# Edge tiles of a block padded to pairs with one addition for two, x loaded back one part per round, unused attention steps on 256 different rows

**Profiler page.** One profiled execution on the slowest core, in us unless ns is written; L12 is line 12 of the kernel. 1 busy time (PEld: TensorE's weight loads), 2 busy tenths in 40 slices (PEclk: granted clock), 3 DMA queues, 4 the chain that ended last, 5 costly groups with the idle time before them and its releaser, 6 DMA issues. The chain is left out here.

```text
span 5648.9 us, 100156 instructions
## 1 busy us (share of the span) xinstructions
PE 4028.8 (71%) x20273; PEld 3270.2 (58%) x20274; DVE 3753.3 (66%) x11373; ACT 2061.3 (36%) x5999; POOL 3373.3 (60%) x3366
## 2 busy tenths in 40 slices
PE   0114665888888888879886777777777777774598
PEld 0112223666666666767675666666666666663498
DVE  8995444777767677776445666666666666663576
ACT  2210000424333342435453444444444444442454
POOL 0213776777777777775005777777777777774300
PEclk9555556989989898999896777677767777775799
DMA  2103555666666666665116666666666666668100
GB/s 76 40 28 83 156 155 155 185 177 189 189 178 194 172 198 174 195 185 155 44 48 180 157 157 158 156 157 156 158 155 157 158 156 157 155 153 84 43 20 26
DMA packets 547568, 780.39 MB, mean 138 GB/s; under 512 B 198308, under 2 KB 414731, under 8 KB 547143
## 3 DMA queue, kind: packets, MB, share of 16 engines
q0 software_dynamic: 184064, 544.81, 36.5%
q1 hardware_dynamic: 363204, 232.08, 16.8%
HBM read 731.35 MB, written 38.76 MB: 136 GB/s over the span
## 5 line engine op out<-in xcount | busy, mean ns | idle before, releaser
L2012 POOL DMA_INDIRECT att_gathered<-rows_dram,att_cols x1664 | 1633.4, 982 | 583.8 <-issue 395.0
L1010 POOL DMA_INDIRECT near_rows<-xn_dram,first_nodes x1620 | 1604.2, 990 | 561.7 <-issue 373.7
L2121 PE MATMUL att_sums_ps<-att_gathered,att_is_dst 128*128 128x260 f32 x3328 | 1305.4, 531 | 349.6 <-ACT att_gathered L2093 334.7
L2121 PEld LDWEIGHTS att_sums_ps<-att_gathered,att_is_dst 128*128 128x128 f32 x3328 | 778.0, 258 | 486.3 <-DVE att_is_dst L2040 341.8
L2093 ACT ACTIVATE att_gathered<-att_gathered 128x64 f32<-128x64 f32 x3328 | 872.1, 332 | 0.0
L2110 PEld LDWEIGHTS att_node_ps<-keep_node,att_to_edge 128*128 128x128 f32 x3328 | 668.6, 251 | 337.9 <-issue 249.1
L1074 DVE TENSOR_TENSOR first_acc<-mix_near_ps,first_acc 128x256 f32 x1320 | 556.2, 421 | 379.2 <-PE mix_near_ps L1026 156.8
L1026 PE MATMUL mix_near_ps<-near_rows,near_is_src 128*128 128x256 bf16 x3960 | 600.3, 288 | 198.0 <-DVE first_acc L1074 123.3
L2110 PE MATMUL att_node_ps<-keep_node,att_to_edge 128*128 x3328 | 553.7, 276 | 216.1 <-DVE att_to_edge L2036 216.1
L2086 ACT ACTIVATE att_gathered<-att_scores 128x8 f32<-128x8 f32 x832 | 173.5, 209 | 1248.6 <-DVE att_scores L2057 1240.7
L1026 PEld LDWEIGHTS mix_near_ps<-near_rows,near_is_src 128*128 128x128 bf16 x3960 | 354.1, 102 | 382.5 <-issue 272.9
(11 more groups left out here) (321 smaller groups left out, 6994.4 us busy)
## 6 DMA issues: line engine op xcount, KB each, us to landing
att_rows<-dst_list SPq DMA_DIRECT2D x832, 128.0 KB
mix_weights<-in_L_ffn_W SPq DMA_DIRECT2D x112, 256.0 KB
att_gathered<-rows_dram,att_cols POOLq DMA_INDIRECT x1664, 3.1
near_rows<-xn_dram,first_nodes POOLq DMA_INDIRECT x1620
mix_weights<-in_L_ffn_Wo SPq DMA_DIRECT2D x56, 256.0 KB
att_cols<-pair_list SPq DMA_DIRECT2D x832, 2.0 KB
xn_dram<-prep_parts SPq DMA_DIRECT2D x7, 1344.0 KB
rows_dram<-mix_rows SPq DMA_DIRECT2D x49, 132.0 KB
```

What stands on the lines that cost most here:

```text
L1010: pool.indirect_dma_start(out=near.rows[:, t % RING, :], out_offset=None, in_=keep.xn_dram[:, :], in_offset=bass.IndirectOffsetOnAxis(ap=k ...
L2012: pool.indirect_dma_start(out=gathered[:, u, g, :], out_offset=None, in_=keep.rows_dram[:, :], in_offset=bass.IndirectOffsetOnAxis(ap=cols ...
L2121: last = pe.matmul(sums_ps[u % TILES][:, 0:ROW], is_dst[:, u % MASKS, g, :], gathered[:, u % ASLOTS, g, 0:ROW], start=(g == 0), stop=(g == ...
```

**Timings so far.**

- median of 3 runs: 5662.21 us (5655.88 to 5664.83)
- profiled execution: 5650.67 us, span 5648.9 us
- busy share: PE 71%, VectorE 66%, GpSimd 60%, ScalarE 36%
- granted TensorE clock, mean: 0.78

**Task.**

```python
x = x + gnn0(layernorm(x), src, dst)   # agg = segment_sum(xn[dst], src); (agg + xn) @ W1 + b1 @ W2 + b2
x = x + ffn0(layernorm(x))             # 8 experts of three layers, mixed by one softmax gate
x = x + gnn1(layernorm(x), src, dst)   # attention, 4 heads: softmax over the edges of each dst, sum of rows of src
x = x + ffn1(layernorm(x))             # the two top experts of 8, gelu, layernorm
```

**Patch.** A block's number of tiles is rounded up to an even one, so that both tiles of a hook belong to the same block. The six matmuls of a hook add up in one PSUM region of 256 columns, and VectorE makes one addition for the two tiles. The number of tiles grows from 1620 to 1660 (20 more hooks in super-block 5), and `MOST` from 235 to 243. In the attention, SyncE issues one of the seven loads of x behind each of the first seven rounds of 16 steps, which are unrolled, where all seven stood ahead of the first round. The padding behind the pair list names 256 nodes, 24 apart, where it named node 0 in all places.

```diff
@@ -55,7 +55,7 @@
 ALONE = 300
 FIRST_HOOKS = 30
 HOOKS = 120
-LAST_HOOKS = 30
+LAST_HOOKS = 50
 NOWHERE = 1 << 14
 ER = 125
 EC = E // ER
@@ -70,7 +70,7 @@
 SB = 7
 NSB = NB // SB
 INC = ALONE + 2 * (FIRST_HOOKS + (NSB - 2) * HOOKS + LAST_HOOKS)
-MOST = -(-SB * (-(-E // P) + NB - 1) // (NB - 1))
+MOST = -(-SB * (-(-E // P) + 2 * NB - 1) // (NB - 1))
 TOK = SB * P
 HALF = TOK // 2
 X1, F1 = 8, 512
@@ -226,6 +226,8 @@
         earlier = found[:, :, 0:NB + 1]
         first_last = s.sb("first_last", [NB, 2])
         met_cols = s.sb("met_cols", [NB, 1])
+        met_odd = s.sb("met_odd", [NB, 1], I32)
+        met_extra = s.sb("met_extra", [NB, 1])
         tie = s.sb("tie", [NB, 1])
         weight = s.sb("weight", [NB, 1])
         weights = past[0:NB, 0:2, :]
@@ -312,7 +314,7 @@
 
                 sp.wait_ge(edges_in, 32)
                 sp.dma_start(keep.dst_list[0:E].rearrange("(p c) -> p c", p=ER), edges[:, 1, :]).then_inc(edges_out, 16)
-                sp.wait_ge(pads_ready, 2)
+                sp.wait_ge(pads_ready, 3)
                 one = lambda ap: ap.rearrange("(a c) -> a c", a=1)
                 sp.dma_start(one(keep.dst_list[E:E + STEP]), padding[:, 0, :]).then_inc(edges_out, 16)
                 sp.dma_start(keep.pair_list[E:E + STEP, :].rearrange("(a c) t -> a (c t)", a=1),
@@ -351,6 +353,8 @@
                                    base=0, pattern=[[-1, P]], channel_multiplier=1).then_inc(consts, 1)
                 made_n.done(pool.memset(zeros[:, :], 0.0))
                 made_n.done(pool.iota(ints[:, :], pattern=[[1, P]], base=0, channel_multiplier=0))
+                pool.iota(padding[:, 1:3, :].rearrange("p a (b t) -> p (a b) t", t=2)[:, :, 0], pattern=[[N // STEP, STEP]], base=0,
+                          channel_multiplier=0).then_inc(pads_ready, 1)
                 made_n.done(pool.iota(bounds_i[:, :], pattern=[[P, NB + 1]], base=0, channel_multiplier=0))
                 made_n.done(pool.iota(small_i[:, 0:NB], pattern=[[P, NB]], base=0, channel_multiplier=1))
                 made_n.done(pool.iota(small_i[:, NB:2 * NB], pattern=[[P, NB]], base=0, channel_multiplier=0))
@@ -481,7 +485,6 @@
 
                 dve.memset(x[:, NB - 1, :], 0.0).then_inc(x_pad, 1)
                 seq.done(dve.memset(eps[:, :], 1e-5))
-                then(dve.memset(padding[:, 1:3, :], 0))
                 dve.memset(padding[:, 0, :], NOWHERE).then_inc(pads_ready, 1)
                 dve.memset(padding[:, 1:3, :].rearrange("p a (b t) -> p (a b) t", t=2)[:, :, 1], NOWHERE).then_inc(pads_ready, 1)
 
@@ -715,6 +718,10 @@
                 dve.wait_ge(first_found, 1)
                 then(dve.tensor_scalar(first_last[:, :], first_ps[:, :], float(-(-E // P) - 1), None, ALU.min))
                 then(dve.scalar_tensor_tensor(met_cols[:, :], first_last[:, 1:2], 1.0, first_last[:, 0:1], ALU.add, ALU.subtract))
+                then(dve.tensor_copy(met_odd[:, :], met_cols[:, :]))
+                then(dve.tensor_scalar(met_odd[:, :], met_odd[:, :], 1, None, ALU.bitwise_and))
+                then(dve.tensor_copy(met_extra[:, :], met_odd[:, :]))
+                then(dve.tensor_tensor(met_cols[:, :], met_cols[:, :], met_extra[:, :], ALU.add))
                 then(dve.scalar_tensor_tensor(weight[:, :], met_cols[:, :], 64.0, tie[:, :], ALU.mult, ALU.add))
                 dve.tensor_scalar(weights[:, 0, :], keep.ident[0:NB, 0:NB], weight[:, 0:1], None, ALU.mult).then_inc(weights_ready, 1)
                 dve.tensor_scalar(weights[:, 1, :], keep.ident[0:NB, 0:NB], met_cols[:, 0:1], None, ALU.mult).then_inc(weights_ready, 1)
@@ -1023,8 +1030,8 @@
 
             pe.wait_ge(near.added, k - 2)
         for n in range(PARTS):
-            last = pe.matmul(sums_ps[at // 2 % 2][:, d * D:(d + 1) * D], near.is_src[:, at % NEAR_MASKS, :],
-                             near.rows[:, at % RING, n * D:(n + 1) * D], start=(n == 0), stop=(n == PARTS - 1))
+            last = pe.matmul(sums_ps[at // 2 % 2][:, 0:D], near.is_src[:, at % NEAR_MASKS, :],
+                             near.rows[:, at % RING, n * D:(n + 1) * D], start=(d == 0 and n == 0), stop=(d == 1 and n == PARTS - 1))
         last.then_inc(near.summed, 1)
 
 
@@ -1063,16 +1070,13 @@
         dve, near = self.dve, self.near
         if 2 * h % BLOCKS_HELD == 0:
             self.load(unit, h)
-        for d in range(2):
-            k, at = unit.first(h) + d, unit.place(h, d)
-            if d == 0:
-
-                dve.wait_ge(near.summed, k + 2)
-            if not (isinstance(k, int) and k < 1):
-                dve.wait_ge(near.added, k)
-            here = self.keep.acc[:, bass.ds(self.blocks[2 * h % BLOCKS_HELD + d], 1), :]
-            dve.tensor_tensor(here, self.sums_ps[at // 2 % 2][:, d * D:(d + 1) * D].rearrange("p (b d) -> p b d", b=1), here,
-                              ALU.add).then_inc(near.added, 1)
+        k, at = unit.first(h), unit.place(h, 0)
+        dve.wait_ge(near.summed, k + 2)
+        if not (isinstance(k, int) and k < 1):
+            dve.wait_ge(near.added, k)
+        here = self.keep.acc[:, bass.ds(self.blocks[2 * h % BLOCKS_HELD], 1), :]
+        dve.tensor_tensor(here, self.sums_ps[at // 2 % 2][:, 0:D].rearrange("p (b d) -> p b d", b=1), here,
+                          ALU.add).then_inc(near.added, 2)
 
 
 def first_neighbours(nc, io, keep, near):
@@ -1362,7 +1366,7 @@
             def _(pool):
                 gather_rows(pool, keep, near, ALONE + RING, INC)
                 for u in range(RING):
-                    pool.wait_ge(near.row_in[u], INC // RING * 16)
+                    pool.wait_ge(near.row_in[u], -(-(INC - u) // RING) * 16)
 
                 pool.wait_ge(a1_taken, NSB + 1)
                 pool.partition_all_reduce(keep.a2_bound[:, :], a2_top[:, :], P, bass.bass_isa.ReduceOp.max).then_inc(node_ready, 1)
@@ -1982,11 +1986,9 @@
                 sp.dma_start(step_edge[:, :], keep.table_dram[0:1, :]).then_inc(tables_in, 16)
                 sp.dma_start(step_block[:, :], keep.table_dram[1:2, :]).then_inc(tables_in, 16)
                 regs = registers(sp, "att_first", ASLOTS)
-                for n in range(NSB):
-                    sp.dma_start(keep.x[:, n * SB:(n + 1) * SB, :],
-                                 keep.x_dram[n * TOK:(n + 1) * TOK, :].rearrange("(b p) d -> p b d", p=P)).then_inc(x_in, 16)
                 sp.wait_ge(tables_in, 32)
-                with sp.Fori(0, AROUNDS) as i:
+
+                def take_steps(i):
                     firsts = step_values(sp, regs, step_edge, i, E)
                     for u, first in enumerate(firsts):
 
@@ -1998,6 +2000,12 @@
                                      ).then_inc(cols_in[u], 16)
                         sp.dma_start(rows[:, u % MASKS, :], keep.dst_list[bass.ds(first, STEP)].partition_broadcast(P)
                                      ).then_inc(rows_in[u % MASKS], 16)
+                for n in range(NSB):
+                    take_steps(n)
+                    sp.dma_start(keep.x[:, n * SB:(n + 1) * SB, :],
+                                 keep.x_dram[n * TOK:(n + 1) * TOK, :].rearrange("(b p) d -> p b d", p=P)).then_inc(x_in, 16)
+                with sp.Fori(NSB, AROUNDS) as i:
+                    take_steps(i)
                 sp.wait_ge(x_in, 16 * NSB)
 
             @block.gpsimd
```

**Effect.** Change in run time: -1.3%.

The changed kernel took 5591.63 us (median of 4 runs, 5585.83 to 5598.25) beside 5663.52 us of the kernel before (4 runs): ratio 0.9874, 95% interval 0.9857 to 0.9892, 71.9 us less.

A forecast was written before the change was run, and what follows sets the result against it. GpSimd's gathers were taken to pace the full super-blocks and the attention, TensorE the last super-block with tiles. +17 +5 +1 -45 -5 -14 = -41 us gave 5620 us, 8 times in 10 between 5592 and 5652.

The forecast's parts named there:

- later load of each super-block: Mixture: MOST of 243 for 235 makes each super-block's rows wait for later additions; +5 us allowed.
- The attention's end: Attention's unused steps: different rows make 36 gathers take 47 us instead of 91, saving about 45 us, plus 5 us of drain.
- The attention's start: Start of the attention: one load of x per round starts the first gather about 14 us earlier, moving the whole stage.
- halving VectorE's additions: Mixture's five full super-blocks: GpSimd's gathers set the pace, so halving the additions buys almost nothing.
- The 40 tiles: Last super-block with tiles: TensorE decides there, and 40 added tiles at 0.41 us each cost about +17 us.
- The four small VectorE operations: In the preparation: four small VectorE operations cost +1 us.
- The other way: Mixture: 40 tiles at gather pace, +52 us; some 25 unused gather row 0, +35 us; near 5685 us; slower given 0.06.

**Why the prediction was right in direction and about half the size.**

The measured gain, 72 us, is a sum of four measured parts, each read from ratios to the kernel before (so each is known to some 9 to 13 us): the two attention parts alone took 1.00% off (57 us); the later load of each super-block, added to that kernel alone, cost 0.28% (16 us); padding to 1660 tiles with two additions kept cost a further 0.48% (27 us); the single addition for two tiles then gave back 1.02% (58 us). The parts depend on this order: 58 us is what the single addition is worth once the tiles are padded and the loads come later. Padding, later load and single addition together gave 15 us, known to 14 us only; in the profiled executions the mixture's last addition moved from 2698.8 to 2690.1 us by them.

- **The attention's end, where different rows in the unused steps were to save 45 us of gathers and 5 us of drain: right in the cause and in the size.** The last 52 gathers took 112.9 us at 86 GB/s before and 67.1 us now, and the attention's last addition starts 7.2 us behind the last gather for 12.6 us; the 5 us had been a guess. With node 0 in all places of the padding again, the changed kernel ran 0.86% slower, 49 us. It is not a matter of row 0: node 3000 in all places cost 52 us.
- **The attention's start, where loading x one part per round was to save 14 us: right in the wait, too large in the sum.** From the last addition of the mixture to the first gather of the attention the time fell from 300.5 to 286.3 us, by 14.2 (to 280.7 us with the two attention parts alone). But the loads of x then travel beside the gathers, and in the first 300 us of the attention 230 gathers ran where 234 did, at 177 GB/s for 157: about 5 us were given back. Up to the last 52 gathers the 1612 ahead of them took 2083.4 us for 2073.2, so 10 us in that execution; with the attention parts alone it was 2077.8 us. What remains of the two attention parts beside the 49 us is 8 us.
- **That halving VectorE's additions would buy almost nothing in the full super-blocks, as GpSimd's gathers set the pace: wrong, and this is the step that failed.** It is the main cause of the gain that was not forecast. With two additions put back and nothing else, the kernel took 5634.3 us, 0.9976 of before, for 0.9874; four full super-blocks took 1276.7 us for 1243.4, and the last addition of the mixture came at 2742.5 us for 2690.1. The forecast read 77 gathers in 100 us as a limit that VectorE could not touch. The pace of the gathers was near its floor, but in the kernel before, TensorE spent 112.4 us waiting for VectorE's additions between 940 and 2510 us (45.7 us after), fell behind the gathers until the ring of 15 tiles was full, and let GpSimd wait up to 3.9 us at a time. Four super-blocks took 1260.8 us; in the changed kernel they take 1243.4, and there GpSimd never waits longer than 0.3 us. What freed TensorE is VectorE's time: a reduction of the same length that nobody waits for, put behind the single addition, brought the ratio back to 0.9973 and the four super-blocks to 1279.7 us. Of these 36 us the gathers, which took 1000 ns for 993 there, account for some 7; for the rest VectorE's lateness is left, with TensorE's waits for its additions at 74.4 us for 45.7 and those for its part of the experts' work at 51.5 us for 10.2.
- **The 40 tiles, forecast +17 us at 0.41 us of TensorE each: too small as a price by itself, too large in the changed kernel.** With two additions they cost 27 us, the last super-block with tiles growing from 166.0 to 190.9 us. With one addition it took 177.6 us for 166.4 before, so 11 us. The price of a tile in TensorE's time left out that each also took VectorE's, which was late there too: before, TensorE waited 10.5 us for the additions and 8.1 us for VectorE's part of the experts' work in that super-block.
- **The later load of each super-block, forecast +5 us: mis-sized, 16 us.** With the threshold of 243 for 235 added to the kernel with the two attention parts and nothing else, TensorE waited 24.6 us in three waits of up to 11.7 us for the next super-block's rows, and four super-blocks took 1277.3 us for 1260.6. By the code the last of these loads waits for exactly as many tiles as the hooks have handed out when it is needed, so its whole transfer is exposed. In the changed kernel TensorE still waits 26.6 us for these loads, but the full super-blocks run at the gathers' pace; what the later load costs there was not measured.
- **The four small VectorE operations, forecast +1 us: as forecast.** The first gather of the graph layer starts at 513.9 us for 512.8.
- **The other way, in which the new tiles cost the gathers' pace and the unused ones gather row 0 slowly, to end near 5685 us: half seen, not the outcome.** The tiles do run at the gathers' pace, 66 in 85 us from 2565 to 2650 us, but the super-block had room for them: before, it had 86 gathers in 167 us. The DMA share does rise at its end, where the unused tiles would lie: between 2650 and 2690 us it is 0.94 at 139 GB/s, against 0.69 at 205 GB/s just before. But the last addition follows the last gather by 15 us (28 us before), so those 15 us are the most that slow gathers can have held it back behind the last one. What different rows would give there was not tried.

So two errors worked against each other: the new tiles and the later load cost 43 us where 22 were forecast, and the single addition gave 58 us that the forecast put at nothing; the attention gave 57 us for the 64 forecast. That the total still came to the edge of the range is in part luck, as the first error took off a third of the second.

**What to carry to other kernels.**

A producer that runs near its full rate is not proof that its consumers are free: look at what the consumers wait for, and add up the length of whole rounds against the floor of the producer's pace. Here 1260.8 us for 960 tiles stood in the trace of before, against an estimate of 1245 us from the same trace (gathers of 0.997 us on the mean between 940 and 2510 us, and 0.30 us between two). Work taken from an engine that is only 74% busy pays when others wait for it in bursts: TensorE waited up to 5.1 us for an addition of 0.42 us. A second copy of the work that nobody waits for tells its time from its latency, if one also looks at what the copy slows elsewhere, here the gathers. A threshold that is rounded up with a padded count should be checked against the order in which the work is handed out: eight tiles later cost 16 us in the kernel with two additions.

**What the runs showed of the hardware.**

- While gathers of 128 rows all read one row, the core's DMA moved 86 to 95 GB/s with the DMA engines at a share of 0.82 to 1.01, against 157 to 160 GB/s at 0.67 or 0.68 with different rows; it was so for row 0 and for row 3000. Single gathers of the attention then took up to 17.0 us from issue to landing in the kernel before, and at most 3.9 us in the changed one. Which part of the memory path holds them back no run here shows.
- GpSimd's gathers got longer when VectorE got more to do in SBUF: 986 ns on the mean in the changed kernel, 997 with an extra reduction of one SBUF operand per hook, 1007 with an extra addition of two; the median stayed at 946 ns in all three, so some gathers lengthen and most do not. Between 940 and 2510 us the three means are 993, 1000 and 1010 ns, and while the first 300 tiles run alone (520 to 880 us) they are 950, 987 and 986 ns. The Trainium skill, on the page "SBUF — State Buffer", section "SBUF: two separate sides", says that a VectorE operation with two SBUF inputs that starts first holds, for its whole length, a pair of ports that GpSimd shares, against a GpSimd operation that reads SBUF. The order of the three means between 940 and 2510 us agrees with that. But the operation of one input lengthened the gathers too, and as much as the other one while the first 300 tiles ran alone, which does not follow from that rule; what lengthens them no run here shows.
